# Scatters of segment sums without a bounds check: dropped rows get rows of their own behind the table

## The diff under test

The scatters of layer 0's sums are issued without a bound. Slots that end no segment get an index of their own, 200000 + slot, one of the 25088 rows behind the nodes, in place of one that is dropped. The index is computed as (last * (2 * dst + 1 - 100000 - pos) + 100000) + pos, with one VectorE operation more than before. The scatters to the output keep their bound.

```diff
--- before.py
+++ after.py
@@ -589,7 +589,6 @@
             pool.memset(hidden[HIDDEN:HIDDEN + 1], 1.0).then_inc(prefilled, 1)
             pool.wait_ge(prefilled, 7)
             bound = pool.to_reg(NODES - 1)
-            half_bound = pool.to_reg(2 * NODES - 1)
             pool.memset(paired[:, :, :, 1], 0.0).then_inc(zeroed, 1)
 
 
@@ -639,8 +638,7 @@
                     pool.wait_ge(rows_out[n % 2], GATHERED * (n // 2))
                 for c in range(n * GROUP, (n + 1) * GROUP):
                     pool.indirect_dma_start(halves1, bass.IndirectOffsetOnAxis(ap=idx_dst[:, c:c + 1], axis=0),
-                                            rows[:, c], None, bounds_check=half_bound, oob_is_err=False
-                                            ).then_inc(rows_out[n % 2], DMA)
+                                            rows[:, c], None).then_inc(rows_out[n % 2], DMA)
 
 
             for b in range(2):
@@ -1301,12 +1299,14 @@
                 st.link(dve.tensor_tensor_scan(opened, same, same, 1.0, ALU.mult, ALU.mult))
 
             segments(dst_ext, same_d[:], last[:], opened[:])
-            TS(idx_tmp[:], dst_f[:], 2.0, 1.0 - 4.0 * NODES, ALU.mult, ALU.add)
+            dve.wait_ge(weights_in, 13 * DMA)
+            st.link(TS(idx_tmp[:], dst_f[:], 2.0, 1.0 - NODES, ALU.mult, ALU.add))
+            st.link(TT(idx_tmp[:], idx_tmp[:], pos[:], ALU.subtract))
             TT(ends_in[:], opened[:], last[:], ALU.mult)
             st.link(TS(openrep[:], ones32[:], opened[:, COLS - 1:], None, ALU.mult))
             st.do(dve.tensor_reduce(crosses[:, 0:1], ends_in[:], AX.X, ALU.max))
             st.link(TT(idx_tmp[:], idx_tmp[:], last[:], ALU.mult))
-            TS(idx_dst[:], idx_tmp[:], 4.0 * NODES, None, ALU.add).then_inc(idx_ready, 1)
+            STT(idx_dst[:], idx_tmp[:], float(NODES), pos[:], ALU.add, ALU.add).then_inc(idx_ready, 1)
 
             st.link(TS(picked[:, 1:2], pos[:, 0:1], float(NODES), None, ALU.add))
             st.link(TS(picked[:, 0:1], dst_f[:, 0:1], 2.0, 1.0, ALU.mult, ALU.add))
```

## The program it belongs to

```python
h = relu(layernorm(x))
# layer 0: a message per edge from h[src], the edge's distance and direction; summed by dst
x = x + zeros(100000, 32).at[dst].add(msg(h[src], edge_weight, edge_attr_3))
h = relu(layernorm(x))
# layer 1: attention with 4 heads; edges are grouped by src, their values come from h[dst]
e = leaky_relu(a_src[src] + a_dst[dst] + b)
att = softmax of e within each src
x = x + mean over heads of segment_sum(att * (h @ w)[dst], src) + bias
```

## Baseline

| what | before |
|---|---|
| measured, median of 3 (lowest, highest) | 1311.05 us (1309.86, 1313.59) |
| the profiled execution: its own time, its span | 1313.35 us, 1311.5 us |
| GpSimd (POOL) busy | 986.0 us, 75% |
| VectorE (DVE) busy | 823.9 us, 63% |
| TensorE matmul (PE) busy | 529.9 us, 40% |
| ScalarE (ACT) busy | 342.3 us, 26% |

### One profiled run, no edit

One profiled execution on the slowest core, in us unless ns is written; L12 is line 12 of the kernel. 1 busy time (PEld: TensorE's weight loads), 2 busy tenths in 40 slices (PEclk: granted clock), 3 DMA queues, 4 the chain that ended last, 5 costly groups with the idle time before them and its releaser, 6 DMA issues.

```text
span 1311.5 us, 10132 instructions
## 1 busy us (share of the span) xinstructions
PE 529.9 (40%) x2732; PEld 449.0 (34%) x2732; DVE 823.9 (63%) x1686; ACT 342.3 (26%) x1247; POOL 986.0 (75%) x997
## 2 busy tenths in 40 slices
PE   0299999999911110001444434444322124130000
PEld 0178888888810000001444423444322124120000
DVE  6679999999878884007888889985523624330000
ACT  1545455555123331001222222222211212200000
POOL 6777767777777777777777777777777777777767
PEclk9999999999965555555555555555555555555555
DMA  5999998110000000025555545541101011010000
GB/s 154 208 238 240 241 245 216 27 41 11 12 11 12 11 12 25 11 89 171 171 182 196 178 157 196 189 142 54 51 19 55 19 52 52 17 42 11 12 10 12
DMA packets 149505, 124.27 MB, mean 95 GB/s; under 512 B 119847, under 2 KB 130789, under 8 KB 143236
## 3 DMA queue, kind: packets, MB, share of 16 engines
q1 hardware_dynamic: 115828, 88.01, 22.5%
q0 software_dynamic: 31600, 21.93, 7.9%
q10 hardware_dynamic: 2016, 13.65, 2.6%
HBM read 65.40 MB, written 62.08 MB: 97 GB/s over the span
## 4 chain that ended last, share of the span: by engine, by line
POOL 44%; issue 15%; DMA 0%; POOLq 0%
POOL arena L661 28%; POOL out_dram L669 14%; POOL halves L641 1%; DMA halves<-carry,idx_carry 0%; POOLq L151 0%; POOL end_state L690 0%; POOL out_dram L694 0%; POOL end_row L677 0%; POOLq L666 0%; POOLq L673 0%
## 5 line engine op out<-in xcount | busy, mean ns | idle before, releaser
L628 POOL DMA_INDIRECT rows<-in_x_dram,idx_src x196 | 209.4, 1069 | 71.2 <-issue 63.3
L641 POOL DMA_INDIRECT halves<-rows,idx_dst x196 | 203.2, 1037 | 61.1 <-issue 61.1
L669 POOL DMA_INDIRECT out_dram<-rows,idx_out x196 | 191.1, 975 | 62.4 <-issue 62.4
L661 POOL DMA_INDIRECT arena<-halves,idx_src x196 | 185.8, 948 | 64.5 <-issue 62.8
L661 POOL DMA_INDIRECT arena<-halves,idx_dst_s x196 | 185.4, 946 | 59.8 <-issue 59.8
L905 PE MATMUL psM<-w2p,arena 65*128 65x384 f32 x392 | 170.1, 521 | 41.0 <-ACT arena L746 23.4
L1413 DVE TENSOR_REDUCE arena<-arena 128x896 f32<-128x1792 f32 x14 | 28.4, 2032 | 192.2 <-DMA arena<-halves,idx_dst_s 192.2
L916 PEld LDWEIGHTS psR<-prods,ident 128*128 128x128 f32 x896 | 125.1, 197 | 38.4 <-issue 2.7
L916 PE MATMUL psR<-prods,ident 128*128 128x112 f32 x896 | 123.8, 278 | 0.5 <-DVE prods L1239 0.5
L996 PE MATMUL psR<-ident,hd 128*128 128x128 f32 x112 | 30.9, 432 | 227.5 <-DVE hd L1468 227.5
L1233 DVE TENSOR_TENSOR prods<-psM,arena 128x384 f32<-128x384 f32 x196 | 106.9, 545 | 0.0
(11 more groups left out here) (224 smaller groups left out, 1350.1 us busy)
## 6 DMA issues: line engine op xcount, KB each, us to landing
halves<-paired SPq DMA_DIRECT2D x24, 1024.0 KB, 6.8
paired<-halves SPq DMA_DIRECT2D x24, 1024.0 KB, 7.6
states<-hd ACTq DMA_DIRECT2D x14, 952.0 KB, 4.0
paired<-in_x_dram SPq DMA_DIRECT2D x24, 512.0 KB
out_dram<-prods SPq DMA_DIRECT2D x24, 512.0 KB, 3.1
arena<-dist_row SPq DMA_DIRECT2D x14, 448.0 KB, 4.9
rows<-in_x_dram,idx_src POOLq DMA_INDIRECT x196
halves<-in_x_dram SPq DMA_DIRECT2D x1, 3136.0 KB, 12.5
```

Of the source, the lines that this page charges most:

```text
L628: pool.indirect_dma_start(x_src[:, c], None, x, bass.IndirectOffsetOnAxis(ap=idx_src[:, c:c + 1], axis=0)).then_inc(x_in[n % 2], DMA)
L641: pool.indirect_dma_start(halves1, bass.IndirectOffsetOnAxis(ap=idx_dst[:, c:c + 1], axis=0), rows[:, c], None, bounds_check=half_bound, o ...
L661: pool.indirect_dma_start(lring[:, b, k * GROUP + t], None, nodes1, bass.IndirectOffsetOnAxis(ap=idx[:, c:c + 1], axis=0)).then_inc(l_in[b ...
L669: pool.indirect_dma_start(out, bass.IndirectOffsetOnAxis(ap=idx_out[:, c:c + 1], axis=0), rows[:, c], None, bounds_check=bound, oob_is_err ...
```

## On the chip

The edit hardly moved the run time (-0.21%).

| | before | after |
|---|---|---|
| measured, median of 15 (lowest, highest) | 1312.09 us (1309.86, 1313.59) | 1309.49 us (1305.89, 1311.02) |
| the profiled execution: its own time, its span | 1313.35, 1311.5 us | 1305.89, 1304.1 us |
| POOL busy | 986.0 us | 980.4 us |

The kernel before was timed again beside the change, hence 1312.09 us in place of 1311.05. The ratio is 0.9979, with a 95% interval of 0.9971 to 0.9987: the change saves 1.7 to 3.8 us. The profiled execution of after is the fastest of its 15, so the difference of the two spans, 7.4 us, must not be taken for the gain.

What follows compares the result with a forecast made beforehand. GpSimd's back-to-back indirect DMA issue was taken to bound the kernel; 196 x 0.027 = 5.3 us off 1311.05 gave 1305.8 us, and 1306.0 us was predicted, range 1302.5 to 1311.8.

Steps and rivals of the forecast that it cites:

- What limits the kernel: Between 288.5 and 552.5 us: GpSimd issues 196 scatters back to back, VectorE is ahead, so quicker scatters shorten the kernel.
- The price of the bound, 27 ns: In layer 0's 196 scatters: bounded 975 ns against unbounded gathers' 948; if all the bound's, 5.3 us go.
- Leaving the disturbed part as it was: In the 196 scatters: the further 62 ns of their mean (1037 against 975), beside busy VectorE, was left unchanged.
- The doubt that the 27 ns belong to the direction: In the 196 scatters: the 27 ns may be the direction's, not the bound's; time stays at 1311 us, chance a third.
- The added VectorE work, small: Around 27 us: two or three more VectorE operations, about 0.7 us, 260 us before their result is read.
- Dropped rows as a cost, the strongest way to slower (1316 us): In the 196 scatters: dropped rows now cost descriptors and writes, 25 ns each, giving 1316 us; slower had chance 0.06.

## Looking back

### Why the prediction had the mechanism right and the gain twice too large

The main cause: the bounds check costs GpSimd 14 ns in each undisturbed scatter (958 ns without it, 972 with it, where free gathers take 944 ns in both executions), and GpSimd issues the 196 scatters back to back, so that 196 x 14 ns = 2.7 us reach the end, of a gain measured as 2.6 and 3.7 us. With the bound put back alone, on the same indices and with nothing dropped, the kernel was 1.0006 times as long as the one before (0.9997 to 1.0015), so the gain was gone; with it on half of the scatters the ratio was 0.9989 (0.9980 to 0.9998), without it 0.9979 (0.9971 to 0.9987) and 0.9971 (0.9961 to 0.9982) in two sets of runs.

- **What limits the kernel: right.** GpSimd was said to issue one indirect DMA after another, with nothing to wait for in this stretch; the idle time before the scatters was 61.1 us before and after, all of it put down to issue. The stretch from the first scatter to the carry's shrank from 265.9 to 262.1 us and nothing later gave that back: from the carry's scatter to the last one it took 1307.87 - 554.39 = 753.5 us before and 1300.42 - 547.96 = 752.5 us after.
- **The price of the bound, 27 ns: the step that failed.** It was taken as the difference between a bounded scatter (about 974 ns) and a free gather (947 ns), two operations that differ in two things. About half of it is the bound's: a scatter takes 958 ns without and 972 ns with it, 14 ns, and the other half stayed, as a free scatter is 958 - 944 = 14 ns slower than a free gather. (The kernel before shows 16 ns, 974 against 958, but that execution reads 3 ns high in its unchanged gathers and output scatters too.) The term was sized at 196 x 27 ns = 5.3 us. By the undisturbed scatters it is 196 x 14 ns = 2.7 us, which lies in the intervals of both measurements (1.7 to 3.8 us and 2.4 to 5.1 us), where 5.3 us lies in neither.
- **Leaving the disturbed part as it was: a small miss.** The scatters that run beside VectorE's work, 62 ns longer in the mean, were taken to stay as they were. The mean of all 196 fell from 1037 to 1017 ns, that is 3.8 us of GpSimd's busy time (203.2 to 199.4 us), as much as the stretch lost and about 1 us more than the 2.7 us of the check. That rest goes with which scatters meet VectorE's work: one of 1.78 and one of 1.95 us had no like after, where the scatters that started at the same places took 0.96 us, and a new one of 2.15 us came elsewhere. The one of 1.95 us was gone too in the run with the bound on every other chunk, though its chunk has the bound there (0.97 us). With the bound on all 196 scatters the mean was 1037, 1039 and 1028 ns in three executions, at medians of 974, 972 and 972. The longer scatters all but vanish once VectorE has run out of work, soon after 512 us. The Trainium skill, in GPSIMD Engine Reference, Specifications, says that GpSimd shares its interfaces to the on-chip memory with VectorE and contends with some of its instructions; the trace agrees as far as that timing goes, and no run here took VectorE's work away to prove it.
- **The doubt that the 27 ns belong to the direction: half true.** It had been put as all or nothing, with a third of the chance on no gain at all. A split wasn't considered, and a split into halves is what happened.
- **The added VectorE work, small: right, and smaller than said.** Two or three operations of 0.7 us in all were foreseen; it was one of 0.36 us and another that grew from 0.26 to 0.36 us, some 257 us before their result is read.
- **Dropped rows as a cost, the strongest way to slower (1316 us): did not come.** A checked scatter takes the same with 2970 rows dropped in all (972 ns, in the run with bounds on the gathers too) as with none (972 ns, with the bound put back alone). The bytes of GpSimd's queue grew from 21.93 to 22.31 MB without a loss that the times show.
- **The forecast itself.** 1306.0 us was forecast in a range of 1302.5 to 1311.8, and 1309.49 us was measured, inside it. That says little: the range reached from almost 9 us faster than the 1311.05 us it started from to no gain at all, and the kernel before measured 1312.09 us beside the change. The gain is what was forecast wrongly: 5.3 us lie outside the measured interval of 1.7 to 3.8 us.

Why the price differs by direction stays open. Behind it may lie what the Trainium skill states in GPSIMD Engine Reference, section When to use GPSIMD: two of GpSimd's cores make a DMA's descriptors, one those that read and the other those that write. If a bound were work of the write side in a scatter and of the read side in a gather, and the slower of the two set the time, a bound could cost 14 ns in the one and 53 ns in the other (a gather took 944 ns without and 997 ns with one). No run here separates the cores, so this is a guess.

### What to carry to other kernels

When GpSimd issues indirect DMAs back to back, tens of nanoseconds in each count: multiply them by the number of issues. Spare rows behind a table, one for each slot, let a masked scatter go without its check. Where issues run beside VectorE's work, take the price from the median of the undisturbed ones and correct it by a kind of issue that wasn't changed; the mean and the sum also hold which of them happened to meet VectorE. A price read from the difference of two operations is only good if they differ in that one thing; where the wanted pair isn't in the trace, give the split between the two causes a place in the forecast. For effects of a quarter of a per cent, time both kernels in the same rounds: the same kernel before measured 1312.09, 1308.97 and 1310.28 us in three sets.

### What the runs showed of the hardware that was not expected

- A bound costs an indirect gather 53 ns (997 against 944 ns), but an indirect scatter 14 ns (972 against 958). A bound on all 588 gathers of this kernel made it 34.4 us slower (1343.36 against 1308.97 us), though it dropped nothing.
- Beside VectorE's work the mean of the gathers rose by more than that: layer 0's, issued while VectorE is busy, went from 1061 to 1069 ns in five executions to 1140 ns in the one with the bound, some 75 ns in place of 53.
- A scatter beside VectorE's work can take twice its time: 1.78 us when it started 0.09 us after a scan, 0.96 us in the changed kernel when it started 0.02 us before the same scan. That the start decides is suggested by the traces; no run moved it alone.
- Dropping 2970 rows took 0.38 MB off GpSimd's queue and no packet: 31600 with and without. But between 300 and 500 us of the kernel before, 148 scatters have 4704 packets, about 32 for the 128 rows of each, so a packet stands for some four rows. With about 15 of 128 rows dropped, hardly a packet would have lost all four, so the count doesn't show what becomes of a packet without a row.
